# Multi-head latent attention on one core: full-precision TensorE work gathered in five slots of a step, three outputs taken two steps late, block copies turned into DMAs

### What is the reference?

```python
c_q = x @ w_q_down                                   # 1024 x 192
q_nope, q_rope = c_q @ w_q_up_nope, rope(c_q @ w_q_up_rope)
c_kv, k_rope = x @ w_kv_down, rope(x @ w_k_rope)     # 1024 x 64 each, shared by all heads
q_lat = einsum('hsd,hdr->hsr', q_nope, w_uk)
scores = (q_lat @ c_kv.T + q_rope @ k_rope.T) / sqrt(192), causal
out_lat = softmax(scores) @ c_kv                     # 64 columns for each head
out = (out_lat @ w_uv.T) @ w_out                     # summed over the 32 heads
x = layernorm(x + out)
x = layernorm(x + ffn(x))                            # 512x512 base, router, 2 of 8 rank-16 experts
```

### Which lines change?

TensorE's fp32 work, which stood in slots 0 to 5 and 9 to 11 of a step, now stands in slots 0, 3, 5, 9 and 11. Output blocks 5, 6 and 7 of a pair are made in slots 1, 2 and 4 of the step after the next one, and the other blocks are spread otherwise. ScalarE's four copies in each step that kept diagonal squares of blocks 6 and 7 in their place (`keep_far`) are gone, and four more DMAs (16 for 12) move those squares. The queries of the pair after are made in slots 6, 7, 10 and 12 instead of 4, 5, 12 and 13. The other engines' work is put in an order that fits; in the first step the second half's latents come before its keys. The core of the diff:

```diff
 def turned_in(g, u):
 
-    return (g, u - LAG) if u >= LAG else (g - 1, u - LAG + UNITS)
+    if g < PAIRS and u in (3, 5):
+        return [u - 3, u - 2]
+    n = u - LAG if g < PAIRS else u - LAG + UNITS
+    return [n] if g >= PAIRS - 1 and n >= LAST_FAR else []
...
+def outputs_in(g, u):
+
+    if g + 1 < PAIRS:
+        return {8: (0,), 13: (1,), 14: (2, 3), 15: (4,)}.get(u, ())
+    return {8: (0,), 12: (1,), 13: (2, 3), 15: (4, 5, 6, 7)}.get(u, ())
...
-            def move_far(n, batch, lo=0, hi=12):
+            def move_far(n, batch, lo=0, hi=16):
+
 
                 sp.wait_ge(far_turned, far_count(n, (11, 15, 7)[batch]))
                 if n >= 1:
                     sp.wait_ge(att_done, 2 * n - batch // 2)
-                for a, b in [(a, b) for b in range(4) for a in range(4) if a != b][lo:hi]:
+                for a, b in [(a, b) for b in range(4) for a in range(4) if a != b or batch == 0][lo:hi]:
...
                 if u == 0 and old:
                     start_attend0(g - 1)
-                    attend(g - 1, 0, 0, 2)
-                if u == 1 and old:
-                    attend(g - 1, 0, 2, 4)
-                if u == 2 and nxt:
+                    attend(g - 1, 0, 0, 4)
+                if u in (1, 2, 4) and g >= 2:
+                    output(g - 2, {1: 5, 2: 6, 4: 7}[u], g)
+                if u == 3 and nxt:
                     fuse_q(g + 1, g)
-                if u == 3 and old:
+                if u == 5 and old:
                     fuse_out(g - 1, g)
-                if u in (4, 5) and nxt:
-                    query(g + 1, 0, u - 4, g)
-                if u == 6 and old:
-                    output(g - 1, 0, g)
-                if u == 7 and old:
-                    output(g - 1, 1, g)
-                if u == 8 and old:
-                    output(g - 1, 2, g)
+                if u in (6, 7) and nxt:
+                    query(g + 1, 0, u - 6, g)
                 if u == 9 and old:
                     start_attend1(g - 1, g)
-                    attend(g - 1, 1, 0, 2)
-                if u == 10 and old:
-                    attend(g - 1, 1, 2, 4)
+                    attend(g - 1, 1, 0, 4)
                 if u == 11 and old:
                     attend(g - 1, 1, 4, 8)
-                if u in (12, 13) and nxt:
-                    query(g + 1, 1, u - 12, g)
-                if u == 13 and not nxt:
+                if u in (10, 12) and nxt:
+                    query(g + 1, 1, u // 2 - 5, g)
+                if u == 14 and not nxt:
                     start_attend0(g)
-                    attend(g, 0, 0, 2)
-                if u == 14 and not nxt:
-                    attend(g, 0, 2, 4)
-                if u == 14 and old:
-                    output(g - 1, 3, g)
-                if u == 15 and old:
-                    for i in range(4, T):
+                    attend(g, 0, 0, 4)
+                if old:
+                    for i in outputs_in(g, u):
                         output(g - 1, i, g)
...
             pe.wait_ge(ld_x1, UNF)
+            latent(1)
             key(1, None)
-            latent(1)
...
-            def keep_far(n, groups):
-
-                act.wait_ge(far_turned, far_count(n, 11))
-                if n >= 1:
-                    act.wait_ge(att_done, 2 * n)
-                for a in groups:
-                    act.activation(far_home(0, a, a), far_group(0, a, a), ACT.Copy).then_inc(far_kept, 1)
...
-                if u in (4, 5) and nxt:
-                    copy_query(g + 1, 0, u - 4, g)
-                if u in (5, 6) and nxt:
-                    turn_query(g + 1, 0, u - 5)
-                if 9 <= u <= 12:
-                    keep_first(g, u - 9)
+                if u in (6, 7) and nxt:
+                    copy_query(g + 1, 0, u - 6, g)
+                if u in (7, 8) and nxt:
+                    turn_query(g + 1, 0, u - 7)
+                if u == 9:
+                    for a in range(4):
+                        keep_first(g, a)
                 if u in (10, 11) and nxt:
                     round_query(g + 1, 0, u - 10)
                 if u == 12 and old:
                     round_attended(g - 1, 1)
-                if u in (12, 13) and nxt:
-                    copy_query(g + 1, 1, u - 12, g)
-                if u in (13, 14) and nxt:
-                    turn_query(g + 1, 1, u - 13)
+                if u in (10, 12) and nxt:
+                    copy_query(g + 1, 1, u // 2 - 5, g)
+                if u in (11, 13) and nxt:
+                    turn_query(g + 1, 1, (u - 11) // 2)
                 if u == 13 and g + 2 < PAIRS:
                     rotary_weights(g + 2)
-                if u == 14:
-                    keep_far(g, (0,))
-                if u == 15:
-                    keep_far(g, (1, 2))
-                if u == 0 and old:
-                    keep_far(g - 1, (3,))
...
                     rest_of_query(g, 1, 0)
+                    rest_of_attended(g - 1, 0)
                     rest_of_query(g, 1, 1)
-                    rest_of_attended(g - 1, 0)
                     keep_near(g - 1)
                 if nxt:
                     rope(g + 1, 0, 0)
                     rope(g + 1, 0, 1)
                     rest_of_query(g + 1, 0, 0)
                     rest_of_query(g + 1, 0, 1)
+                if nxt:
+                    rope(g + 1, 1, 0)
                 if old:
                     rest_of_attended(g - 1, 1)
                 if nxt:
-                    rope(g + 1, 1, 0)
                     rope(g + 1, 1, 1)
...
                     turn_far(g - 1, 13)
+                    turn_far(g - 1, 14)
                 if u == 1 and old:
-                    turn_far(g - 1, 14)
                     turn_far(g - 1, 15)
-                if u == 2 and old:
                     scale_attended(g - 1, 0)
-                if u == 4 and old:
-                    rest_of_n(g - 1, g)
+                if u == 2 and g == 0:
+                    key_rotary(1)
+                if u == 2 and g >= 2:
+                    add_output(g - 2, 5, g)
+                    add_output(g - 2, 6, g)
+                if u == 3 and g == 0:
+                    rest_of_key(1)
+                    first_rope(1, 0)
+                if u == 4 and nxt:
+                    latent_weights(g + 1, g)
+                if u == 4 and g >= 2:
+                    add_output(g - 2, 7, g)
+                if u == 4 and g == 0:
+                    first_rope(1, 1)
+                if u == 5 and old:
                     invert(g - 1, 1)
-                if u in (5, 6, 7):
-                    turn_far(g, u - 1)
-                if u == 1 and g == 0:
-                    key_rotary(1)
-                if u in (3, 4) and g == 0:
-                    first_rope(1, u - 3)
-                if u == 4 and g == 0:
-                    rest_of_key(1)
                 if u in (5, 6) and g == 0:
                     first_rest(1, u - 5)
-                if u == 6 and g == 1:
+                if u == 6 and old:
+                    rest_of_n(g - 1, g)
+                if u in (5, 6, 7, 8):
+                    turn_far(g, u - 1)
+                if u == 9 and g == 1:
                     dve.wait_ge(ld_y, UNF)
-                if u == 6 and old:
-                    add_output(0, g)
-                if u == 7 and old:
-                    add_output(1, g)
-                if u in (8, 9, 10):
+                if u == 9 and old:
+                    add_output(g - 1, 0, g)
+                if u in (9, 10, 11):
                     turn_far(g, u - 1)
-                if u == 8 and old:
-                    add_output(2, g)
                 if u == 11:
                     invert(g, 0)
-                    turn_far(g, 10)
                 if u == 12 and old:
                     scale_attended(g - 1, 1)
-                if u == 13:
+                if u == 12:
                     turn_far(g, 11)
-                if u == 14 and nxt:
+                if u == 13 and nxt:
                     turn_far(g, 12)
-                if u == 14 and old:
-                    add_output(3, g)
                 if u == 15 and not nxt:
                     scale_attended(g, 0)
-                if u == 15 and old:
-                    for i in range(4, T):
-                        add_output(i, g)
+                if u > 9 and old:
+                    for i in outputs_in(g, u):
+                        add_output(g - 1, i, g)
```

More of the change, by code:

```diff
@@ L35 @@
 NEAR, LAST_FAR = 4, 12
+MOVES = (16, 12, 12)
 ST_W = 256
@@ L70 @@
 ATT_BANK = 7
-PRE = {"cq0_0": 0, "cq0_1": 1, "m": 4, "ka": 5, "a_0": 6, "b_0": 7, "mask": 4, "kb": 5, "cq1_0": 3, "cq1_1": 1}
+PRE = {"cq0_0": 0, "cq0_1": 1, "m": 4, "ka": 5, "a_0": 6, "b_0": 7, "mask": 4, "cq1_0": 3, "cq1_1": 1, "kb": 5}
 LAST_OUT = (0, 1, 2, 3, 7, 4, 0, 1)
@@ L79, in turned_in, with output_job @@
 def turned_in(g, u):
-    return (g, u - LAG) if u >= LAG else (g - 1, u - LAG + UNITS)
+    if g < PAIRS and u in (3, 5):
+        return [u - 3, u - 2]
```

(119 more changed lines are left out.)

2 lines of the change are left out of this document (removed).

### Where does the old version spend its time?

How to read it: one execution, slowest core, us unless ns; L and a number is a source line. 1 busy time by engine, 2 the same in 40 slices (tenths; PEclk the granted TensorE clock), 3 DMA queues, 4 the chain that set the end, 5 groups by cost and what they waited for, 6 DMA issues and landing times.

```text
span 685.3 us, 11062 instructions
## 1 busy us (share of the span) xinstructions
PE 649.7 (95%) x3215; PEld 443.0 (65%) x3215; DVE 545.8 (80%) x1209; ACT 468.4 (68%) x1008; POOL 435.7 (64%) x390
## 2 busy tenths in 40 slices
PE   7967999999999999999999999999999999889895
PEld 3455666676767676666666666667666767555874
DVE  1578688888888888888888888888888888858765
ACT  2367768595858686867777786859585868565624
POOL 1024968777686959595959686877768695503551
PEclk9989999999999999999999999999999999999999
DMA  8436747566565747474837474756656564851003
GB/s 306 127 103 186 180 127 186 148 155 179 142 185 123 203 121 200 111 212 100 209 97 187 121 197 130 172 163 162 170 140 189 125 163 117 217 151 48 1 1 122
DMA packets 91515, 102.37 MB, mean 149 GB/s; under 512 B 13889, under 2 KB 74689, under 8 KB 91201
## 3 DMA queue, kind: packets, MB, share of 16 engines
q1 hardware_dynamic: 85696, 93.81, 51.5%
q10 hardware_dynamic: 5760, 7.87, 3.9%
HBM read 35.83 MB, written 2.23 MB: 56 GB/s over the span
## 4 chain that ended last, share of the span: by engine, by line
PE 64%; POOL 9%; ACT 7%; DVE 6%; DMA 5%; issue 5%; SPq 3%; ACTq 0%; POOLq 0%; DVEq 0%
PE bank_ps L606 15%; PE bank_ps L583 9%; PE bank_ps L585 7%; PE bank_ps L587 7%; DMA swp<-raw 3%; POOL swp L1081 3%; POOL raw L1085 3%; POOL raw L1082 3%; PE bank_ps L629 3%; PE bank_ps L630 2%; PE bank_ps L631 2%; PE bank_ps L723 2%; SPq L451 2%; PE bank_ps L564 2%; ACT far_sb L912 2%
## 5 line engine op out<-in xcount | busy, mean ns | idle before, releaser
L1209 DVE CUSTOM_DVE_ANT_0 bank_ps<-bank_ps,maskrow 128x128 f32<-128x128 f32 (+7 forms) x256 | 194.9, 762 | 81.2 <-PE bank_ps L587 79.8
L912 ACT ACTIVATE far_sb<-bank_ps,low_col 128x1024 f32<-128x1024 f32 (+3 forms) x128 | 121.8, 951 | 93.7 <-DVE low_col L1209 93.6
L606 PE MATMUL bank_ps<-turned,values 128*64 128x512 f32 (+3 forms) x768 | 141.9, 498 | 2.0 <-ACT turned L928 2.0
L583 PE MATMUL bank_ps<-key_hi,q_hi 128*128 128x512 f32 (+5 forms) x384 | 124.4, 378 | 12.7 <-ACT far_sb L912 4.6
L1227 DVE STREAM_TRANSPOSE far_sb<-far_sb 128x1024 f32<-128x1024 f32 (+3 forms) x124 | 127.9, 1040 | 0.5
L583 PEld LDWEIGHTS bank_ps<-key_hi,q_hi 128*128 128x128 f32 x384 | 66.9, 190 | 83.9 <-issue 54.4
L1081 POOL TENSOR_TENSOR swp<-swp,cos_sin 64x512 f32<-64x512 f32 x60 | 77.0, 1284 | 58.4 <-DMA swp<-raw 53.5
L585 PE MATMUL bank_ps<-key_lo,q_hi 128*128 128x512 f32 (+5 forms) x384 | 111.7, 345 | 0.0
L587 PE MATMUL bank_ps<-key_hi,q_lo 128*128 128x512 f32 (+5 forms) x384 | 111.1, 344 | 0.0
L1092 POOL TENSOR_TENSOR q_lo<-raw,q_hi 128x512 fp32r<-128x512 f32 x60 | 76.6, 1287 | 52.0 <-ACT q_hi L867 50.7
L606 PEld LDWEIGHTS bank_ps<-turned,values 128*64 128x64 f32 x768 | 48.4, 136 | 67.7 <-issue 61.0
(11 more groups left out here) (166 smaller groups left out, 1089.1 us busy)
## 6 DMA issues: line engine op xcount, KB each, us to landing
turned<-far_sb SPq DMA_DIRECT2D x192, 128.0 KB, 2.9
turned<-far_sb SPq DMA_DIRECT2D x180, 96.0 KB, 2.2
turned<-far_first SPq DMA_DIRECT2D x192, 56.0 KB, 2.2
qw_sb<-in_qw SPq DMA_DIRECT2D x16, 576.0 KB, 4.5
ow_sb<-in_ow SPq DMA_DIRECT2D x16, 576.0 KB, 6.0
att<-inv_rows SPq DMA_DIRECT2D x64, 128.0 KB, 3.3
swp<-raw ACTq DMA_DIRECT2D x120, 64.0 KB, 2.6
y<-in_x SPq DMA_DIRECT2D x1, 2048.0 KB, 12.2
```

Of the source, the lines that this page charges most:

```text
L583: pe.matmul(o, q_hi[:, h, qs], key_hi[:, h, keys], start=True, stop=False)
L606: mm = pe.matmul(bank_ps[R * h:R * h + R, ATT_BANK, s:], values[:, j, :], turned_keys(c, h, j), start=(j == 0), stop=(j == 4 * c + 3))
L912: act.activation(o, scores, ACT.Exp, scale=-1.0, bias=low_col[:, u:u + 1], accum_out=sum_col[:, u // 8, column(u):column(u) + 1]).then_inc ...
L1209: dve.tensor_tensor_reduce(out=o, in0=o, in1=maskrow[:, S - width(u):], scale=-SCALE, scalar=BIG, op0=ALU.add, op1=ALU.min, accum_out=low_ ...
```

### How fast was the old version?

| what | value |
|---|---|
| time, median of 3 runs | 689.05 us (685.43 to 689.54) |
| the profiled execution's own time, and its span | 687.13 us, 685.3 us |
| TensorE busy (PE) | 649.7 us, 95% of the span |
| VectorE busy (DVE) | 545.8 us, 80% |
| ScalarE busy (ACT) | 468.4 us, 68% |
| GpSimd busy (POOL) | 435.7 us, 64% |
| PE busy from 20 to 30, 30 to 40, 40 to 60, 60 to 100 us | 10.00, 7.73, 14.10, 36.43 us |
| PE busy from 180 to 300 us | 119.18 of 120 us |
| PE busy from 540 to 600, 600 to 640, 640 to 686 us | 57.70, 33.97, 37.43 us |
| ScalarE's copies of blocks 6 and 7 (L921) | 64 of 1057 ns, 67.6 us |
| VectorE's transposes of probabilities (L1227) | 124 of 1040 ns, 127.9 us |

### What was predicted before the run?

The prediction took TensorE to bound the steps, busy for 29.72 of 29.90 us. It summed 689 - 13 (visits) - 1 (start) + 3 (waits for exponentials) = 678 us, with a range of 671 to 687 us.

### Did it help?

Run time went up by 5.1%.

The changed kernel takes 722.14 us (median of 4 runs, 718.22 to 724.72), the one before 687.24 us (684.62 to 689.54): a ratio of 1.0509, 95% interval 1.0468 to 1.055. The profiled execution took 724.21 us.

A forecast was written before the change was run, and what follows sets the result against it.

The forecast's parts named there:

- only work or bubbles taken from TensorE shorten a step: All steps: TensorE, busy 29.72 of 29.90 us, bounds them; removing ScalarE's copies, about 4 us a step, does not shorten them.
- Fewer visits take TensorE's time away: Steady steps keep five of nine full-precision visits; 60 visits fewer at 0.19 us save 11.4 us, taken as 13 us.
- That this shortens the kernel: Whole kernel: the 13 us of TensorE's time saved on visits comes off the 689 us.
- What comes back: Long slots 9, 11 and thin slots 1, 2, 13: scores wait at times for exponentials, 0.2 us a step, 3 us.
- The rival: Slots 1 to 4, 12 to 14: starved VectorE and ScalarE cost TensorE over 1 us a step, 692 us; slower by over 1%: 0.05.
- The start: Reordered start, where TensorE is busy 14.10 of the 20 us from 40 to 60 us: may give 1 us.

### Why was the prediction wrong?

The forecast was 678 us with a range of 671 to 687 us, and 0.05 for slower by over 1%. The kernel took 722.14 us against 687.24 us before.

**The main cause, which no term of the sum held.** The prediction looked at TensorE, VectorE and ScalarE and left out GpSimd. The changed kernel loses 22.3 us in 14 waits ahead of output block 4 in slot 15. They are waits for the low part of the attention's result, which GpSimd now makes behind three rotary operations of 1.3 us for the next pair's queries; stretches at the lower clock follow some of these waits and add to the loss. With only GpSimd's order put back the kernel took 691.13 us, which gives back 31 of the 35 us. Between the profiled executions it is 33.5 us: 21.6 us less idle time of TensorE and 11.9 us less busy time, most of it the clock (10.7 us). The order hurts because the queries reach GpSimd late: they leave beside or behind 1.15 MB of weight loads, and in the step that was read they were used 6.27 us after their issue. With only the loads moved behind other transfers that became 2.98 us, and the kernel took 690.0 us. The step that failed is "only work or bubbles taken from TensorE shorten a step", used as if nothing else could lengthen one: the sum put a new wait for GpSimd at nothing, without a reason. GpSimd's 64% of the span looked like room; it was a chain of some 16 us from the arrival of the queries (324.31 us) to the low part (340.29 us), and its deadline, slot 15, was never compared with it.

**Fewer visits take TensorE's time away.** A visit is a turn of TensorE from the rounded fp32r products to plain fp32 work and back. The claim, 0.19 us for each of 60 visits and 11 to 13 us in all, held as busy time. Two visits a step merged in the kernel before took 7.5 us of busy time away, 0.26 us each. The changed kernel with GpSimd's order put back is busy for 639.9 us against 649.7, 9.8 us less at a slightly lower mean clock (0.984 against 0.988); with the loads moved back instead it is busy for 636.7 us, 13.0 us less, at 0.990.

**That this shortens the kernel.** This step failed as well. The kernel before with only the attention's visits merged took 692.49 us against 687.48, slower by 0.8%, for its idle time grew by 13.0 us against the 7.5 us saved. Scores wait for the exponentials of two units before, so work in a slot also gives VectorE and ScalarE time to catch up. Gathered in slots 9 and 0, it leaves VectorE idle there for 2.33 and 1.28 us, against 1.59 and 0.58 us before, and TensorE has less work in the slots behind them, so it comes to the next scores before their exponentials are done.

**What comes back.** VectorE and ScalarE were named as those who would take part of it back, at 0.2 us a step and 3 us in all. The term was mis-sized: with GpSimd's order put back there are 13.4 us of idle time more than before. That is about the size of the 13.3 us of new waits in slots 3 and 5, 1.0 us a step. They end when VectorE has emptied a PSUM bank of one of the output blocks 5, 6 and 7, which the change makes and adds in the step after the next one. In one step of the changed kernel the additions of blocks 5 and 6 ran back to back from 307.93 to 309.21 us; the second transpose of slot 3 started at 308.76 us, after the first of them, and the fusing of the query weights at 309.35 us, after the second. With GpSimd's order put back and block 5 added a slot earlier besides, the transpose's wait of 7.0 us in all vanished, that of the fusing grew from 3.9 to 19.9 us, and the kernel took 702.93 us. With these three outputs made in slot 15 of the same step instead, it took 693.87 us, and 17.7 us of waits for exponentials stood in place of the 13.3 us. By these two runs VectorE is short of time in either form.

**The rival.** The prediction's other outcome was that the gathered slots starve VectorE and ScalarE, with over 1 us a step of waits in slots 1 to 4 and 12 to 14, and 692 us. Without the GpSimd stall the time is near that, 691.13 us, but in part by luck: the rival had 17 us of waits eat 14 us of savings, while 13.4 us of idle time ate 9.8 us of busy time, and the waits stand in slots 3 and 5 for PSUM banks. A chance of 0.05 for slower was too low: it stood for that rival alone, though the change moved the work of five engines.

**The start.** 1 us less was taken for the reordered first step. In the profiled executions TensorE's first attention matmul started at 71.0 us in the changed kernel and at 68.7 us before; with GpSimd's order put back it was 69.5 us. No gain shows; the small difference was not tested by itself.

**What stays open.** Why the loads run beside or ahead of the queries was read from traces alone. SyncE's 24 block moves ahead of the loads take 15.6 to 18.9 us in the changed kernel and 15.6 to 16.9 us with GpSimd's order put back, so a step that TensorE's wait lengthens lets the loads get ahead (315.93 against 318.04 us), while with the order put back the queries were issued at 303.40 and the loads at 305.15 us. By this reading the stall feeds itself, which was not tried apart. Nor does the loads' lead alone set the wait: where loads and queries left together (278.00 and 277.98 us) the wait that followed was 2.38 us, and where the loads left 2.1 us ahead it was 2.02 us. Nor was it tried what the queries' later slots do alone, or ScalarE's copies removed with the four DMAs a step that replaced them.

### What carries over to other kernels?

When a change moves a producer later or changes an engine's order, follow each result on to the slot that needs it, on every engine, also on those busy for two thirds of the span; compare the arrival with the deadline. A small transfer that an engine waits for can lose 3 us to large loads that leave beside it or just ahead, as here to loads of 1.15 MB.

Work that sits between a producer and its consumer is cover. Gathering it saves the turns between the two kinds of products, and with them TensorE's time, but count what the thin slots left behind need from the engines that follow.

Where TensorE hardly waits in the steady steps, as here, expect time taken from one engine to come back as waits, unless the next engine has slack in that very slot: 7.5 us saved brought 13.0 us of idle time in one kernel, 9.8 us saved went with 13.4 us in the other.

### What did the runs show of the hardware?

A wait of TensorE does not always lower its clock. In the changed kernel stretches at 0.50 (1.2 GHz) began at the end of or behind five of the 14 waits for the attention's low part, of 1.84 to 2.67 us; behind four others, of 1.42 to 2.38 us, the clock stayed at 1.00 (2.4 GHz), and so it did behind the short ones. The wait of 2.38 us before 301.99 us left it at 1.00, and the 16 matmuls behind it took 2.38 us; that of 2.02 us before 340.39 us was followed by 1.80 us at 0.50. Ahead of the second one TensorE had been busy without a pause from 313.06 us on; ahead of the first there had been another wait, of 1.02 us, before 296.20 us. That this made the difference is not shown.

Turns between fp32r and plain fp32 products cost TensorE time. With 29 of them merged in the kernel before it was busy for 7.5 us less, 0.26 us each.

Twice the view of waits did not name the engine that was waited for: it has "issue" where a result of GpSimd was missing, and ScalarE's exponentials where VectorE had to empty a bank. In both cases the times of the neighbours told it: the output matmul started 0.10 us after the end of GpSimd's operation, and the transpose between the ends of VectorE's two additions; with the first of these moved ahead, the transpose's wait was gone.
